# The same attention stages in another order on every engine

### Which function is being tuned?

```python
x = tgt + _mha(tgt, tgt, sWq, sbq, sWk, sbk, sWv, sbv, sWo, sbo, tgt_mask, H)
x = x + _mha(x, encoder_out, cWq, cbq, cWk, cbk, cWv, cbv, cWo, cbo, src_tgt_mask, H)
x = x + (jax.nn.relu(x @ W1 + b1) @ W2 + b2)
...
scores = jnp.einsum('bhqd,bhkd->bhqk', q, k) / np.sqrt(dk).astype(np.float32)
scores_ = jax.nn.softmax(jnp.where(allow, scores, NEG), axis=-1)
scores_ = scores_ * allow.astype(scores_.dtype)
distcum = jnp.cumsum(scores_, axis=-1)
dist_scores = jnp.sqrt(jnp.clip((disttotal - distcum) * position_effect, 0.0, None))
total_effect = jnp.clip(jnp.exp(dist_scores * gamma), 1e-05, 100000.0)
attn = jax.nn.softmax(jnp.where(allow, scores * total_effect, NEG), axis=-1)
out = jnp.einsum('bhqk,bhkd->bhqd', attn, v)
x = _layer_norm(query + query2, ln1_w, ln1_b)
ff = jax.nn.relu(x @ W1.T + b1) @ W2.T + b2
x = _layer_norm(x + ff, ln2_w, ln2_b)
```

### Which lines change?

All lists of the order are new: `STEADY`, `FILL`, `DRAIN` and the ages. The ages run from 0 to 7 where they ran from 0 to 8, the steady part has nine turns where it had eight, and `FILL` and `DRAIN` are different lists of the remaining stages. Stages, tiles, buffers and instructions are the same, each engine only meets them in another order.

```diff
--- before.py
+++ after.py
@@ -32,174 +32,156 @@
 SCALE = float(DK) ** -0.5
 
 STEADY = (
-    "MASK.1 get.Q.1 PV.2.2 Q.1 D2.2.1 LG.2.0 PV.2.3 S.1.0 OT.2 get.OT.2 N.2.2 V.2 S.1.1 N.2.3 OP.2 MAX.1.0 K.0 "
-    "SUB.1.0 MAX.1.1 X1 get.V.2 LG.2.1 T.1.0 S.2.2 T.1.1 get.OP.2 D3.2.0 SUB.1.1 LN.0.0 D3.2.1 PX.1.0 S.2.3 PV.1.0 "
-    "COPY.2.2 LN.0.1 get.K.0 COPY.2.3 PX.1.1 NX.0 N.1.0 S.1.2 X2T LOADM.1 PM.2.1 K.2 get.X2T get.K.2 MAX2.2.0 "
-    "MAX.1.2 MASK.0 SUB.1.2 MAX.2.2 PV.1.1 get.H.1.0 H.1.0 N.1.1 S.1.3 T.1.2 VL PV.1.2 PX.1.2 T.2.0 S.0.0 H.1.1 "
-    "T.1.3 MAX.1.3 get.VL E1.2.2 PX.2.0 SUB.1.3 LOADM.0 H.1.2 KM.2 SUB2.2.0 get.H.1.1 PX.1.3 STORE PV.1.3 SUB.2.2 "
-    "MAX2.2.1 N.1.2 MAX.0.0 PV.2.0 KM.1 OT.1 SUB.0.0 get.H.1.2 N.1.3 get.OT.1 N.2.0 D2.2.2 S.0.1 get.H.1.3 H.1.3 OUT "
-    "OP.1 Y.1 SUB.2.3 E1.2.3 V.1 MAX.0.1 get.OP.1 X3 T.0.0 get.V.1 MAX.2.3 PX.0.0 LN.1.1 LOADC PX.0.1 PM.2.2 S.0.2 "
-    "T.0.1 get.Y.1 PX.2.1 PV.0.0 T.2.1 SUB.0.1 H.0.0 H.0.1 LOADX LN.1.0 H.0.2 MAX.0.2 NX.1 N.0.0 get.H.0.0 SUB2.2.1 "
-    "PM.2.3 get.H.0.1 H.0.3 get.H.0.2 KM.0 get.H.0.3 SUB2.2.2 D2.2.3 T.0.2 SUB.0.2 D3.2.2 Y.0 MAX2.2.2 S.0.3 Q.0 "
-    "LG.2.2 Q.2 PV.0.1 S.2.0 T.0.3 get.Y.0 PX.0.2 SUB.2.0 LG.2.3 S.2.1 get.Q.0 MAX.0.3 PV.0.2 get.Q.2 PV.0.3 V.0 "
-    "SUB.0.3 K.1 D3.2.3 OT.0 COPY.2.0 PX.0.3 SUB.2.1 N.0.1 MAX.2.0 N.0.2 COPY.2.1 E1.2.0 PV.2.1 SUB2.2.3 get.V.0 "
-    "get.K.1 OP.0 T.2.2 get.OT.0 T.2.3 PM.2.0 MAX.2.1 N.0.3 MAX2.2.3 D2.2.0 E1.2.1 PX.2.2 PX.2.3 N.2.1 get.OP.0")
+    "T.2.1 S.1.0 D2.2.0 V.1 MAX.1.0 K.0 get.Q.0 V.0 T.2.3 SUB.1.0 D2.2.1 N.2.1 N.2.2 S.1.1 PX.2.1 MAX.1.1 get.V.1 "
+    "N.2.3 PV.2.1 E1.2.1 PM.2.0 PV.2.2 PM.2.1 T.1.0 PV.2.3 get.K.0 V.2 SUB.1.1 PV.1.0 get.V.0 PX.2.3 S.1.2 N.1.0 "
+    "LG.2.0 D3.2.0 PX.1.0 get.V.2 MAX.1.2 LG.2.1 OT.2 T.1.1 SUB2.2.0 K.1 SUB.1.2 S.2.2 get.OT.2 OP.2 VL MAX2.2.0 "
+    "LOADX get.K.1 PX.1.1 D3.2.1 COPY.2.2 get.VL OUT X1 T.2.0 get.OP.2 S.2.3 PX.2.0 LN.0.1 COPY.2.3 LN.0.0 T.1.2 "
+    "PV.2.0 S.1.3 get.X2T get.K.2 X2T K.2 MAX.2.2 NX.0 E1.2.2 H.1.0 get.H.1.0 PX.1.2 PV.1.1 get.H.1.1 N.2.0 LOADM.0 "
+    "PX.1.3 S.0.0 H.1.1 T.1.3 E1.2.3 MASK.1 MAX.1.3 SUB.1.3 PV.1.2 MAX.2.3 get.H.1.2 PV.1.3 STORE get.OT.1 LOADC "
+    "get.H.1.3 KM.2 PX.0.0 N.1.1 MAX.0.0 get.H.0.0 S.0.1 SUB.0.0 PX.0.1 N.1.2 LG.2.2 H.1.2 T.0.0 OT.1 get.H.0.1 "
+    "get.H.0.2 N.1.3 D2.2.2 MAX.0.1 SUB.2.2 SUB.0.1 H.1.3 get.H.0.3 get.OP.1 MAX.0.2 N.0.0 SUB.0.2 MASK.0 SUB.2.3 "
+    "PX.0.2 D2.2.3 OP.1 S.0.2 PM.2.2 LN.1.1 PV.0.0 H.0.0 LG.2.3 D3.2.2 PX.0.3 T.0.1 MAX.0.3 H.0.1 S.0.3 get.Y.1 Y.1 "
+    "MAX2.2.1 SUB.0.3 LN.1.0 MAX2.2.2 H.0.2 H.0.3 X3 KM.1 T.0.2 PM.2.3 get.Q.2 NX.1 COPY.2.0 SUB2.2.1 get.Y.0 Y.0 "
+    "T.0.3 KM.0 PV.0.1 PV.0.2 LOADM.1 Q.2 PV.0.3 N.0.1 S.2.0 N.0.2 OT.0 S.2.1 SUB2.2.2 D3.2.3 N.0.3 MAX.2.0 MAX2.2.3 "
+    "SUB.2.0 OP.0 get.OT.0 COPY.2.1 T.2.2 Q.0 SUB2.2.3 E1.2.0 get.OP.0 MAX.2.1 Q.1 SUB.2.1 PX.2.2 get.Q.1")
 FILL = (
-    "get.Q.0@0 Q.0@0 MASK.1@0 KM.0@0 MAX.0.0@0 SUB.0.0@0 K.0@0 get.K.0@0 V.0@0 get.V.0@0 K.1@0 get.K.1@0 get.K.0@1 "
-    "K.0@1 MAX.0.1@0 SUB.0.1@0 K.2@0 MAX.0.2@0 S.0.0@0 S.0.1@0 T.0.0@0 MASK.0@0 LOADC@0 get.K.2@0 LOADX@0 V.1@0 "
...
+    "MASK.1@0 MAX.0.0@0 K.0@0 LOADX@0 get.K.0@0 Q.0@0 LOADC@0 K.0@1 get.Q.0@0 MASK.0@0 get.K.0@1 S.0.0@0 SUB.0.0@0 "
+    "K.1@0 V.0@0 get.K.1@0 get.V.0@0 PX.0.0@0 LOADX@1 MAX.0.1@0 KM.0@0 SUB.0.1@0 K.2@0 S.0.1@0 MAX.0.2@0 SUB.0.2@0 "
...
 DRAIN = (
-    "PV.2.2@10 D2.2.1@11 STORE@8 MASK.1@12 PM.2.1@11 Q.1@12 PV.2.3@10 S.1.0@12 KM.2@12 SUB2.2.0@11 N.2.2@10 OT.2@10 "
...
-    "get.OP.2@15 OT.2@15 OUT@14 OP.2@15 X1@15 LN.0.0@15 X2T@15 PX.2.3@15 get.OT.2@15 LN.0.1@15 get.X2T@15 "
-    "get.H.1.0@15 NX.0@15 get.H.1.1@15 H.1.0@15 H.1.1@15 get.H.1.2@15 get.Y.1@15 H.1.2@15 H.1.3@15 OUT@15 LN.1.0@15 "
-    "Y.1@15 get.H.1.3@15 X3@15 LN.1.1@15 NX.1@15")
+    "PM.2.0@12 T.2.1@11 D2.2.0@12 get.Q.0@14 S.1.0@13 MAX.1.0@13 SUB.1.0@13 PX.2.1@11 V.1@13 D2.2.1@12 N.2.1@11 "
...
+    "N.2.3@15 get.OP.2@15 X1@15 LN.0.0@15 SUB2.2.3@15 X2T@15 get.OT.2@15 H.1.0@15 LN.0.1@15 OUT@14 H.1.1@15 H.1.2@15 "
+    "H.1.3@15 NX.0@15 Y.1@15 get.X2T@15 get.Y.1@15 get.H.1.0@15 X3@15 get.H.1.1@15 get.H.1.2@15 LN.1.0@15 "
+    "get.H.1.3@15 NX.1@15 LN.1.1@15 STORE@15 OUT@15")
 AGE_WORDS = (
-    "LOADX",
-    "LOADM.0",
-    "K.0 get.K.0 LOADC KM.0 Q.0 get.Q.0 V.0 K.1 get.V.0 get.K.1",
-    "LOADM.1 K.2 get.K.2 MASK.0 S.0.0 MAX.0.0 KM.1 SUB.0.0 S.0.1 V.1 MAX.0.1 T.0.0 get.V.1 PX.0.0 PX.0.1 S.0.2 T.0.1 "
-    "PV.0.0 SUB.0.1 MAX.0.2 N.0.0 T.0.2 SUB.0.2 S.0.3 PV.0.1 T.0.3 PX.0.2 MAX.0.3 PV.0.2 PV.0.3 SUB.0.3 OT.0 PX.0.3 "
-    "N.0.1 N.0.2 OP.0 get.OT.0 N.0.3 get.OP.0",
-    "MASK.1 get.Q.1 Q.1 S.1.0 S.1.1 MAX.1.0 SUB.1.0 MAX.1.1 T.1.0 T.1.1 SUB.1.1 PX.1.0 PV.1.0 PX.1.1 N.1.0 S.1.2 "
-    "MAX.1.2 SUB.1.2 PV.1.1 N.1.1 S.1.3 T.1.2 PV.1.2 PX.1.2 T.1.3 MAX.1.3 SUB.1.3 KM.2 PX.1.3 PV.1.3 N.1.2 OT.1 "
-    "N.1.3 get.OT.1 OP.1 get.OP.1 H.0.0 H.0.1 H.0.2 get.H.0.0 get.H.0.1 H.0.3 get.H.0.2 get.H.0.3 Y.0 Q.2 S.2.0 "
-    "get.Y.0 SUB.2.0 S.2.1 get.Q.2 COPY.2.0 SUB.2.1 MAX.2.0 COPY.2.1 E1.2.0 PM.2.0 MAX.2.1 D2.2.0 E1.2.1",
-    "D2.2.1 LG.2.0 V.2 get.V.2 LG.2.1 S.2.2 D3.2.0 D3.2.1 S.2.3 COPY.2.2 COPY.2.3 PM.2.1 MAX2.2.0 MAX.2.2 VL T.2.0 "
-    "get.VL E1.2.2 PX.2.0 SUB2.2.0 SUB.2.2 MAX2.2.1 PV.2.0 N.2.0 D2.2.2 SUB.2.3 E1.2.3 MAX.2.3 PM.2.2 PX.2.1 T.2.1 "
-    "SUB2.2.1 PM.2.3 SUB2.2.2 D2.2.3 D3.2.2 MAX2.2.2 LG.2.2 LG.2.3 D3.2.3 PV.2.1 SUB2.2.3 T.2.2 T.2.3 MAX2.2.3 "
-    "PX.2.2 PX.2.3 N.2.1",
-    "PV.2.2 PV.2.3 OT.2 get.OT.2 N.2.2 N.2.3 OP.2 X1 get.OP.2 LN.0.0 LN.0.1 NX.0 X2T get.X2T get.H.1.0 H.1.0 H.1.1 "
-    "H.1.2 get.H.1.1 get.H.1.2 get.H.1.3 H.1.3 Y.1 X3 LN.1.1 get.Y.1 LN.1.0 NX.1",
+    "LOADX LOADM.0",
+    "K.0 get.K.0 LOADC MASK.0 KM.0 LOADM.1 Q.0",
+    "get.Q.0 V.0 get.V.0 K.1 get.K.1 get.K.2 K.2 S.0.0 MASK.1 PX.0.0 MAX.0.0 S.0.1 SUB.0.0 PX.0.1 T.0.0 MAX.0.1 "
+    "SUB.0.1 MAX.0.2 N.0.0 SUB.0.2 PX.0.2 S.0.2 PV.0.0 PX.0.3 T.0.1 MAX.0.3 S.0.3 SUB.0.3 KM.1 T.0.2 T.0.3 PV.0.1 "
+    "PV.0.2 PV.0.3 N.0.1 N.0.2 OT.0 N.0.3 OP.0 get.OT.0 get.OP.0 Q.1 get.Q.1",
+    "S.1.0 V.1 MAX.1.0 SUB.1.0 S.1.1 MAX.1.1 get.V.1 T.1.0 SUB.1.1 PV.1.0 S.1.2 N.1.0 PX.1.0 MAX.1.2 T.1.1 SUB.1.2 "
+    "PX.1.1 T.1.2 S.1.3 PX.1.2 PV.1.1 PX.1.3 T.1.3 MAX.1.3 SUB.1.3 PV.1.2 PV.1.3 get.OT.1 KM.2 N.1.1 get.H.0.0 N.1.2 "
+    "OT.1 get.H.0.1 get.H.0.2 N.1.3 get.H.0.3 get.OP.1 OP.1 H.0.0 H.0.1 H.0.2 H.0.3 get.Q.2 COPY.2.0 get.Y.0 Y.0 Q.2 "
+    "S.2.0 S.2.1 MAX.2.0 SUB.2.0 COPY.2.1 E1.2.0 MAX.2.1 SUB.2.1",
+    "D2.2.0 D2.2.1 E1.2.1 PM.2.0 PM.2.1 V.2 LG.2.0 D3.2.0 get.V.2 LG.2.1 SUB2.2.0 S.2.2 VL MAX2.2.0 D3.2.1 COPY.2.2 "
+    "get.VL T.2.0 S.2.3 PX.2.0 COPY.2.3 PV.2.0 MAX.2.2 E1.2.2 N.2.0 E1.2.3 MAX.2.3 LG.2.2 D2.2.2 SUB.2.2 SUB.2.3 "
+    "D2.2.3 PM.2.2 LG.2.3 D3.2.2 MAX2.2.1 MAX2.2.2 PM.2.3 SUB2.2.1 SUB2.2.2 D3.2.3 MAX2.2.3 T.2.2 SUB2.2.3 PX.2.2",
+    "T.2.1 T.2.3 N.2.1 N.2.2 PX.2.1 N.2.3 PV.2.1 PV.2.2 PV.2.3 PX.2.3 OT.2 get.OT.2 OP.2 X1 get.OP.2 LN.0.1 LN.0.0 "
+    "get.X2T X2T NX.0 H.1.0 get.H.1.0 get.H.1.1 H.1.1 get.H.1.2 get.H.1.3 H.1.2 H.1.3 LN.1.1 get.Y.1 Y.1 LN.1.0 X3 "
+    "NX.1",
     "OUT",
     "STORE",
 )
-TURNS = range(8, 16)
+TURNS = range(7, 16)
```

### What does the profiler show before the change?

One profiled execution on the slowest core, in us unless ns is written; L12 is line 12 of the kernel. 1 busy time (PEld: TensorE's weight loads), 2 busy tenths in 40 slices (PEclk: granted clock), 3 DMA queues, 4 the chain that ended last, 5 costly groups with the idle time before them and its releaser, 6 DMA issues. The chain is left out here.

```text
span 1248.7 us, 53555 instructions
## 1 busy us (share of the span) xinstructions
PE 1035.8 (83%) x23584; PEld 623.3 (50%) x23584; DVE 845.1 (68%) x1436; ACT 775.9 (62%) x1219; POOL 608.6 (49%) x504
## 2 busy tenths in 40 slices
PE   5796778879898988989898898988889898877664
PEld 3453545545554555555554555555555555544332
DVE  3454767767876868777676777777777777776552
ACT  3345565856757667666666667675767667664651
POOL 4025352653646454545555454454735556454750
PEclk9897999999999989989899999999999999999777
DMA  4100000000000001000000000000010000000000
GB/s 146 35 13 7 3 24 11 15 25 2 16 24 15 25 3 37 2 15 24 15 24 15 24 2 29 11 16 24 24 29 3 20 15 4 2 12 3 10 5 14
DMA packets 18899, 23.15 MB, mean 19 GB/s; under 512 B 1648, under 2 KB 14320, under 8 KB 18544
## 3 DMA queue, kind: packets, MB, share of 16 engines
q1 hardware_dynamic: 18672, 19.74, 5.2%
HBM read 15.54 MB, written 4.19 MB: 16 GB/s over the span
## 5 line engine op out<-in xcount | busy, mean ns | idle before, releaser
L728 ACT ACTIVATE pt<-t_ps 128x512 f32<-128x512 f32 x352 | 193.5, 594 | 100.0 <-PE t_ps L535 98.8
L951 POOL TENSOR_SCALAR km<-kx,const 128x512 f32<-128x512 f32 x192 | 130.6, 699 | 206.9 <-PE s_ps L520 112.4
L535 PE MATMUL t_ps<-const,ss 128*128 128x128 f32 x1408 | 203.8, 288 | 26.9 <-issue 13.0
L771 DVE TENSOR_REDUCE mx<-s_ps 128x16 f32<-128x1024 f32 x128 | 155.9, 1218 | 97.3 <-PE s_ps L512 95.3
L535 PEld LDWEIGHTS t_ps<-const,ss 128*128 128x128 f32 x1408 | 163.9, 147 | 90.0 <-issue 87.2
L914 POOL TENSOR_TENSOR ex<-sm,mxa 128x512 f32<-128x512 f32 x64 | 96.0, 1500 | 208.5 <-DVE mxa L796 208.0
L930 POOL TENSOR_TENSOR ex<-ex,distg 128x512 f32<-128x512 f32 x64 | 111.5, 1743 | 127.4 <-DVE rtot L806 127.3
L558 PEld LDWEIGHTS m_ps<-vb,pt 128*32 128x32 f32 x10240 | 112.3, 113 | 119.3 <-issue 118.8
L558 PE MATMUL m_ps<-vb,pt 128*32 128x18 f32 x10240 | 127.9, 189 | 49.1 <-issue 27.2
L779 DVE TENSOR_TENSOR ss<-s_ps,mx 128x1024 f32<-128x1024 f32 x128 | 155.6, 1215 | 8.3
L940 POOL TENSOR_TENSOR ss<-te,mxb 128x512 f32<-128x512 f32 x64 | 116.6, 1822 | 59.7 <-DVE mxb L817 47.8
(11 more groups left out here) (86 smaller groups left out, 1620.5 us busy)
## 6 DMA issues: line engine op xcount, KB each, us to landing
cT<-ctx_in SPq DMA_DIRECT2D x16, 256.0 KB, 2.9
xA<-x SPq DMA_DIRECT2D x16, 256.0 KB, 2.9
mask_in<-mask SPq DMA_DIRECT2D x32, 128.0 KB, 2.7
out<-yo SPq DMA_DIRECT2D x16, 256.0 KB, 3.0
W<-weights SPq DMA_DIRECT2D x1, 1536.0 KB, 8.8
const<-consts SPq DMA_DIRECT2D x1, 832.0 KB, 10.0
W<-weights SPq DMA_DIRECT2D x1, 192.0 KB, 2.5
const<-consts SPq DMA_DIRECT2D x1, 178.0 KB, 3.8
```

The costliest lines, as they stand in the source:

```text
L535: last = tr(t_ps[:, q, j * P:(j + 1) * P], ss[t % SS][:, c:c + P], ident)
L728: A(pt[t % PT][:, 4 * q:4 * q + 4, :], t_ps[:, q, :].rearrange("p (m t) -> p m t", m=4), ACT.Exp).then_inc(probs_ready, 2 if short else 1)
L771: v.tensor_reduce(out=mx[:, f, :].rearrange("p (r j) -> p r j", r=ROWS), in_=heads(s_ps[:, :, 0:QH * SEQ]), op=ALU.max, axis=AX.X).then_in ...
L951: last = g_.tensor_scalar(km[f][:, j, :], kx[f][:, :], head_rows[:, j:j + 1], 1.0, ALU.mult, ALU.mult)
```

### What were the times without the change?

| | us |
|---|---|
| median of 3 runs | 1247.29 |
| lowest, highest | 1241.07, 1249.92 |
| profiled execution, its own time | 1250.48 |
| span of the profiled execution | 1248.7 |
| TensorE busy with matmuls | 1035.8 (83%) |
| TensorE busy with weight loads (beside matmuls) | 623.3 (50%) |
| VectorE busy | 845.1 (68%) |
| ScalarE busy | 775.9 (62%) |
| GpSimd busy | 608.6 (49%) |

### Did it help?

Change in run time: -6.9%.

The changed kernel takes 1159.36 us (median of 4 runs, 1154.7 to 1167.58) against 1246.13 us before (4 runs, 1241.07 to 1249.92). The ratio is 0.9313, with a 95% interval of 0.925 to 0.9377: the medians lie 87 us apart. The profiled execution of the changed kernel took 1167.58 us with a span of 1165.8 us, 82.9 us less than the span before.

The account below looks back on a forecast made before the run. The prediction took TensorE to bound the steady part, so only its idle time and the two ramps could move. Its sum was 1247.3 - 16 (steady periods) - 3 (ramps) = 1228 us, range 1196 to 1260.

Parts of the forecast that it names:

- 1.2 of the 7.8 us come back net per group, over 13 steady periods 16 us: Steady part: of 7.8 us without a matmul in each 69.0 us group, 1.2 us return net, 16 us in all.
- TensorE gets more work between a producer and its user: New steady list: seven stages between H.1.3 and Y.1 (was one), three between Y.0 and Q.2 (was two).
- It ends slower if in-order ScalarE evicts late: V.1, K.0, V.0 evicted late by ScalarE: TensorE loses 1.8 us more per group, 1276 us; slower by over 1%: 0.20.
- The ramps: First 60 us (21.7 us without a matmul) and last 69 us (clock 0.70): together 3 us saved.
- TensorE bounds the kernel in its steady part: From 400 to 800 us, matmuls busy 179.3 and 175.6 of 200 us each, VectorE only 147.8 and 145.7.

### Why was the prediction right in its direction and wrong in its size?

**The forecast.** It was 1228 us with a range of 1196 to 1260, faster by over 1% with a chance of 0.51. The measured time is 1159.36 us against 1246.13, a ratio of 0.9313 (0.925 to 0.9377). The direction was right, though at a chance of 0.51 it was hardly forecast; the time lies 37 us below the range.

**The main cause.** The steady list makes the kernel faster, by a shorter turn for each group that passes. With both steady lists repeated over all turns and no ramps of their own (the stages of the first and last groups outside the steady turns) the kernels took 1177.6 and 1255.0 us, 77.5 us apart, where the whole change brought 87. Over eight steady turns a turn took 71.3 us before and 65.8 after. TensorE stood without a matmul for 8.5 us of a turn before and for 5.5 after, and another 2.5 us went from the busy time that is recorded for the same matmuls. Part of the busy time is the clock, 0.97 before and 0.98 after in these turns, but not all: in two turns with the clock granted in full, one of each kernel and with 1475 matmuls each, it was 61.9 and 59.0 us.

**The step that failed is the term "1.2 of the 7.8 us come back net per group, over 13 steady periods 16 us".** The mechanism was right and the term too small. The measured amount is 5.5 us per steady turn, or 4.4 us on average over the 15 distances from group to group, 66 us. The term was small for two reasons. First, 1.2 us was a guess from three placements, with no wait of the trace put against each. Second, the 7.8 us of time without a matmul were taken as all that could come back. Of what came back, 3.0 us per turn were such time and 2.5 us stood under "busy", where the ends of matmuls are modelled. A busy share of 88% in the steady part therefore left more room than it seemed to.

**"TensorE gets more work between a producer and its user" was the right mechanism.** The forecast named Y.1, Q.2 and X3 as the products that gain such distance. With Y.1 put back directly behind OP.1 and Q.2 two stages nearer to Y.0, and nothing else, the kernel took 1241.5 us where it took 1177.6 us: 63.9 us, or 3.4 us per turn, on average from group to group, from two of the placements that the forecast had valued at 1.2 us net together with all the rest. The trace shows three new waits of TensorE, once per turn each: 2.0 us for the eviction of Q.2 by ScalarE, 0.8 us for that of a feed-forward product, and 0.5 us for xL, which Q.2 reads and the eviction of Y.0 writes. Of the 56.1 us between the two spans 40.2 are more time without a matmul, and 15.9 are more busy time of the same matmuls at a lower mean clock, 0.932 against 0.953. So here a product that came before ScalarE's own list was ready for it held up TensorE in every turn.

That engines meet only at semaphores is also what the Trainium skill says in "Trainium Architecture — The Big Picture", section "Inside one NeuronCore": each engine has its own instruction stream and they run in parallel, synchronized only through semaphores. The trace agrees: Q.2 had ended at 649.59 us, ScalarE came to its eviction at 651.40, and TensorE, at PV.0.2, waited 1.98 us for the bank while it had other stages in its list behind.

This does not mean that these two placements are what the change brought. Six moves in the old list, meant to take away late releases, brought 15.8 us, and 14.6 us of the 18.0 between their spans lie before the first group's layer norm; from group to group it went from 69.0 to 68.8 us. TensorE's time without a matmul did fall by 24.0 us in that trace, but at a clock of 0.931 instead of 0.942 its busy time rose by 6.0, and the steady turns got no shorter. So two moves spoiled most of the good list, and these six did not mend the old one. What may stand in the way is seen in the order of time of the kernel before, with V.0 (L456), K.1 (L442), OT.0 (L572) and PV.2.1 (L558) directly behind each other (start, length, then the idle time before and what ended it):

```profile
887.18 1.04 PE L558 MATMUL m_ps<-vb,pt 128*32 128x18 f32 x89 [0.19 <-issue]
...
888.14 1.21 DVE L796 TENSOR_REDUCE mxa<-sm 128x16 f32<-128x1024 f32 x1
888.37 1.15 PE L456 MATMUL m_ps<-W,xA 128*64 128x64 f32 x32
889.27 0.25 DVE L827 RECIPROCAL rz<-m_ps 128x16 f32<-128x16 f32 x1
889.55 0.29 DVE L829 TENSOR_TENSOR on<-m_ps,rz 128x128 f32<-128x128 f32 x1
889.62 1.27 ACT L660 ACTIVATE vb<-m_ps 64x512 f32<-64x512 f32 x2 [1.51 <-PE m_ps L456]
...
889.99 1.10 PE L442 MATMUL m_ps<-cT,W 128*128 128x512 f32 x2 [0.47 <-DVE on L829]
...
891.04 0.63 PE L572 MATMUL m_ps<-const,on 128*128 128x128 f32 x4
891.18 0.69 ACT L651 ACTIVATE kx<-m_ps,V 128x512 f32<-128x512 f32 x1 [0.29 <-PE m_ps L442]
...
892.01 0.73 PE L558 MATMUL m_ps<-vb,pt 128*32 128x18 f32 x64 [0.35 <-ACT kx L651]
```

The old list has seven stages in a row that all fill one of the two m_ps banks: PV.0.2, PV.0.3, V.0, K.1, OT.0, PV.2.1, OP.0. K.1 waits until VectorE, busy with a row maximum from 888.14 to 889.35, has divided PV.0.3 and freed its bank. OT.0 starts at 891.04, just behind the end of the eviction of V.0 at 890.89, and PV.2.1 just behind that of K.1. In the new list at most four such stages stand in a row, with scores or transpositions between, which use other banks. That this is what makes the difference fits the traces, but no run isolated it: it is argued, not shown.

**"It ends slower if in-order ScalarE evicts late"** was named for V.1, K.0 and V.0. There it stayed small: in the changed kernel TensorE's waits for the eviction of a value product are 0.5 us at the longest. But a late eviction by in-order ScalarE is the largest of the new waits when Q.2 is moved.

**The ramps.** The forecast gave them 3 us together. The stretch ahead of the first group's layer norm is 15.2 us shorter, and that alone was five times as much. It is not due to the new ramps: with the steady lists alone the same stretch is 195.0 and 178.6 us, 16.4 us apart. With the new list over all turns, without its ramps, the ratio is 0.9383 (0.9327 to 0.9439) against 0.9313 (0.925 to 0.9377): about 9 us, not told apart from none. The old ramps were worth nothing that shows: 1.0008 (0.9968 to 1.0048) without them.

**"TensorE bounds the kernel in its steady part"** is true in one sense and was misleading in another. When the matmuls of V.0, V.1 and V.2 were issued twice, the kernel took 35 us more in the new order and 28 us more in the old one, in the traces 2.0 us more from group to group in both. TensorE's busy time rose by 42.1 and 31.6 us, and its time without a matmul hardly moved (168.8 to 165.1 us and 212.9 to 215.9). So work added to TensorE was not taken in by its waits. But these waits belong to the order, not to the work: the new list took 44.1 us of them away with the same matmuls.

**Open.** Which of the many placements carry the 5.5 us per steady turn, apart from the two whose loss was measured together, what the 2.5 us under "busy" consist of, and whether a wait's effect on the clock belongs to its price, is not settled.

### What carries over to other kernels?

In a kernel whose engines follow fixed lists and share few banks, the time between the end of a product and the moment when the evicting engine's own list comes to it is worth as much as work: one product placed two stages early had TensorE wait 2.0 us in every turn. Price a new order by walking through each handover with the rows (when is the bank filled, what stands ahead of its eviction, who needs the bank next), and not by the idle share of the busiest engine, which held only part of what could be gained. Here two moves spoiled most of the good list, and six moves did not mend the poor one, so compare whole lists. And give times per turn from turns of the steady part: an average from the first group to the last also holds the short distances when the pipeline empties.

### What did the runs show of the hardware that had not been expected?

The mean granted clock of TensorE depends on the order of the same work. The kernel before, timed beside the kernels that repeat a steady list, had 0.935 to 0.951 over its runs, and the new list over all turns 0.953 to 0.961. With its two placements undone it had 0.931 to 0.938. It does not simply follow the time: the old list with six stages moved had 0.931 to 0.940 and was faster than without the moves, at 0.937 to 0.949. The kernel before had 0.940 to 0.953 beside the kernels with doubled matmuls, and 0.950 to 0.958 with its own matmuls doubled. In the list with the two placements undone, the clock was at half from 652.6 to 662.8 us, right behind a wait of 1.98 us, and in full for 10.2 us before and behind. So part of what a wait costs, and part of why added matmuls cost less than their length, may be a change in the share of time at 1.2 GHz. It is not the main cause here: the records hold two levels only, full and half, so 0.941 and 0.958 mean (1 - 0.941) x 2 x 1248.7 = 147 and (1 - 0.958) x 2 x 1165.8 = 98 us at half clock, 49 us less, at the most 25 of the 83 us between the spans, and the turns shown at full clock differ by more than the steady turns on average (7.0 and 5.5 us).
